# Up stage of a product-key expert layer: one fp32 product against three fp16 products, with both tables split in stage 1

## The diff under test

Both tables are now split into two fp16 parts in stage 1 by VectorE, in eight groups for each half of the tokens: the up table in the first half (stored to DRAM and fetched again), the down table in the second, through one buffer. The plain fp32 `first_down` is gone, and only 6 of the 16 down steps of block 0 come before the fold of the keys, where all 16 did. In the loop, VectorE writes the products of a chunk of 16 tokens into a ring of 4 buffers; ScalarE copies a buffer to fp16, GpSimd subtracts that from the buffer to get the second fp16 part, and `up` makes three fp16 products out of the parts. A buffer of the ring is free when GpSimd has read it. `up` is no longer woven into `spread`; it comes behind both spreads of a block, and down steps stand between the spreads. A chunk of the mask holds 16 neighbouring tokens, where it held 8 of each half of the tile.

```diff
...
-TURN_FIRST, TURN_AT = 11, 5
-UP_EARLY, DOWN_AT = 18, 2
-UP_TURN = 1
-SIM_AT = 20
-UP_FIRST = EB - 4
-SPLIT_FIRST = 8
+FOLD_AT, SIM_AT, TURN_FIRST = 6, 14, 7
+MID = EB // 2 - 1
+SHIFT, GROUP = 4, 4
+GROUPS = EB // GROUP
+RING = 4
...
-        up_w = carve(EB, DIM)
+        up_parts = carve(EB, 2, DIM, dt=F16)
         feat_parts = [carve(2, DC * GT, dt=F16)]
         res_row = [carve(DIM)]
+        ring = carve(RING, 512)
...
+            sp.wait_ge(s_split, GROUPS)
+            sp.dma_start(up_store, down_parts).then_inc(s_upst, 16)
+            store_rows(0, 2)
+            sp.wait_ge(s_upst, 16)
+            sp.dma_start(table_in, t["down"]).then_inc(s_tab, 16)
...
-            sp.dma_start(up_w, t["up"]).then_inc(s_up, 16)
+            sp.dma_start(up_parts, up_store).then_inc(s_up, 16)
...
+            def product_rests(i, par, r):
+                for ch in range(8):
+                    pool.wait_ge(s_hi, (2 * i + r) * 8 + ch + 1)
+                    at = r * P + ch * 16
+                    pool.tensor_tensor(act_parts[:, par, :, at:at + 16, 1],
+                                       ring[:, ch % RING, :].rearrange("p (b t) -> p b t", t=16),
+                                       act_parts[:, par, :, at:at + 16, 0], ALU.subtract).then_inc(s_lo, 1)
+            def block_rests(i, par, last=False):
+                product_rests(i, par, 0)
+                product_rests(i, par, 1)
+                if not last:
+                    split_features(i + 2, feat_parts[par], par)
...
+            def product_parts(i, par, r, first, end):
+                for ch in range(first, end):
+                    act.wait_ge(s_gf, (2 * i + r) * 8 + ch + 1 + 2)
+                    at = r * P + ch * 16
+                    nc.scalar.activation(act_parts[:, par, :, at:at + 16, 0],
+                                         ring[:, ch % RING, :].rearrange("p (b t) -> p b t", t=16),
+                                         ACT.Copy).then_inc(s_hi, 1)
...
+            split_features(feat_first, 0, 16)
+            split_features(feat_parts[1], 1, 16)
+            gelus(0, 0, 0, FOLD_AT)
             act.wait_ge(s_bpe, 2)
             nc.scalar.activation(w_sim[:, :, :].rearrange("p c n -> p (c n)"), folded, ACT.Copy,
                                  scale=1.0 / X_SCALE).then_inc(s_bact, 1)
+            gelus(0, 0, FOLD_AT, BQ)
...
+                other = 1 - par
+                product_parts(i, par, 0, 0, 4)
                 copy_turned(2 * i + 1)
+                gelus(i + 1, other, AHEAD, AHEAD + 1)
+                product_parts(i, par, 0, 4, 8)
+                gelus(i + 1, other, AHEAD + 1, MID)
+                product_parts(i, par, 1, 0, 4)
+                gelus(i + 1, other, MID, BQ)
+                product_parts(i, par, 1, 4, 8)
                 if loads is not None:
-                    split_features(i + 2, par, loads)
-                gelus(i + 1, 1 - par, AHEAD, AHEAD + TURN_AT, back)
+                    split_features(feat_parts[par], par, loads)
                 copy_turned(2 * i + 2)
-                gelus(i + 1, 1 - par, AHEAD + TURN_AT, BQ, back)
                 if loads is not None:
-                    gelus(i + 2, par, 0, AHEAD, back)
+                    gelus(i + 2, par, 0, AHEAD)
...
-            first_down(0, 0, 4, BQ)
+            down(0, feat_first, 2, FOLD_AT)
...
-            def spread(i, r, between=None):
-                for ch in range(PAIRS // 8):
+            def spread(i, r, first, end):
+                for ch in range(first, end):
                     if ch == 0:
                         pe.wait_ge(s_oh, 2 * i + r + 1)
                     pe.wait_ge(s_gf, (2 * i + r) * 8 + ch + 1)
                         ins = nc.tensor.matmul(o, hot_a[:, tt, :], hot_b_lo[:, tt, :],
                                                start=False, stop=True)
                     ins.then_inc(s_g, 1)
-                    if between and ch % 2:
-                        up(*between[:3], between[3] + ch // 2, between[3] + ch // 2 + 1)
-            def up(i, par, r, first, end):
-                if first == 0:
-                    pe.wait_ge(s_gf, (2 * i + r) * 8 + 8 + 2)
-                    pe.wait_ge(s_of, 2 * i + r + 2)
-                for b in range(first, end):
-                    ins = nc.tensor.matmul(ps[:, 7, r * DIM:(r + 1) * DIM], acts[:, par, b, r * P:(r + 1) * P],
-                                           up_w[:, b, :], start=(b == 0), stop=(b == EB - 1))
-                if end == EB:
-                    ins.then_inc(s_o, 1)
+            def up(i, par, r):
+                pe.wait_ge(s_lo, (2 * i + r) * 8 + 8 + RING)
+                pe.wait_ge(s_of, 2 * i + r + 2)
+                for b in range(EB):
+                    for n, (x, w) in enumerate(((0, 0), (0, 1), (1, 0))):
+                        ins = nc.tensor.matmul(ps[:, 7, r * DIM:(r + 1) * DIM],
+                                               act_parts[:, par, b, r * P:(r + 1) * P, x],
+                                               up_parts[:, b, w, :], start=(b == 0 and n == 0),
+                                               stop=(b == EB - 1 and n == 2))
+                ins.then_inc(s_o, 1)
...
             sim(0, 0, [0])
-            pe.wait_ge(s_split, 2 * SPLIT_FIRST)
-            pe.wait_ge(s_fsplit, 1)
-            down(1, 1, 0, 1)
+            down(0, feat_first, FOLD_AT, SIM_AT)
             sim(0, 0, [1])
-            down(1, 1, 1, SPLIT_FIRST)
-            first_down(1, 1, SPLIT_FIRST, TURN_FIRST)
+            down(0, feat_first, SIM_AT, BQ)
+            pe.wait_ge(s_fsplit, 2)
+            down(1, feat_parts[1], 0, TURN_FIRST)
             turn_picks(0, 0)
-            first_down(1, 1, TURN_FIRST, BQ)
-            spread(0, 0)
+            down(1, feat_parts[1], TURN_FIRST, BQ)
+            def block_tail(i, par):
+                other = 1 - par
+                up(i, par, 0)
+                sim(i + 1, other, [1])
+                up(i, par, 1)
+                turn_picks(i + 1, 0)
+                pe.wait_ge(s_fsplit, i + 3)
+                down(i + 2, feat_parts[par], 0, AHEAD)
+                sim(i + 2, par, [0])
+            spread(0, 0, 0, 4)
+            turn_picks(0, 1)
+            spread(0, 0, 4, 8)
+            sim(1, 1, [0])
+            spread(0, 1, 0, 8)
             pe.wait_ge(s_up, 16)
-            up(0, 0, 0, 0, UP_TURN)
-            turn_picks(0, 1)
-            up(0, 0, 0, UP_TURN, UP_FIRST)
-            sim(1, 1, [0])
-            spread(0, 1, (0, 0, 0, UP_FIRST))
-            up(0, 0, 1, 0, SIM_AT)
-            sim(1, 1, [1])
-            up(0, 0, 1, SIM_AT, UP_FIRST)
-            pe.wait_ge(s_fsplit, 2)
-            pe.wait_ge(s_split, EB)
-            down(2, 0, 0, TURN_AT)
-            turn_picks(1, 0)
-            down(2, 0, TURN_AT, AHEAD)
-            def full_block(i, par, more):
-                other = 1 - par
-                spread(i, 0, (i - 1, other, 1, UP_FIRST))
+            block_tail(0, 0)
...
+            def two_spreads(i, other):
+                parts = feat_parts[other]
+                spread(i, 0, 0, 4)
                 turn_picks(i, 1)
-                up(i, par, 0, 0, UP_EARLY)
-                sim(i + 1, other, [0])
-                spread(i, 1, (i, par, 0, UP_EARLY))
-                up(i, par, 0, UP_EARLY + 4, EB)
-                sim(i + 1, other, [1])
-                down(i + 1, other, AHEAD, AHEAD + DOWN_AT)
-                up(i, par, 1, 0, UP_FIRST)
-                down(i + 1, other, AHEAD + DOWN_AT, AHEAD + TURN_AT)
-                turn_picks(i + 1, 0)
-                down(i + 1, other, AHEAD + TURN_AT, BQ)
-                if more:
-                    pe.wait_ge(s_fsplit, i + 2)
-                    down(i + 2, par, 0, AHEAD)
+                down(i + 1, parts, AHEAD, AHEAD + 1)
+                spread(i, 0, 4, 8)
+                down(i + 1, parts, AHEAD + 1, MID)
+                spread(i, 1, 0, 4)
+                down(i + 1, parts, MID, BQ)
+                spread(i, 1, 4, 8)
             with pe.Fori(1, NBLK - 2, 2) as i:
                 for n in range(2):
-                    full_block(i + n, 1 - n, True)
-            full_block(NBLK - 2, 1, False)
+                    two_spreads(i + n, n)
+                    block_tail(i + n, 1 - n)
...
+                def split_table(g):
+                    b = EB - GROUP * (g + 1)
+                    src = table_in[:, b:b + GROUP, :]
+                    link(V.tensor_scalar(down_parts[:, b:b + GROUP, 0, :], src, table_scale[:, 0:1], None, ALU.mult))
+                    V.scalar_tensor_tensor(out=down_parts[:, b:b + GROUP, 1, :], in0=src,
+                                           scalar=table_scale[:, 0:1], in1=down_parts[:, b:b + GROUP, 0, :],
+                                           op0=ALU.mult, op1=ALU.subtract).then_inc(s_split, 1)
...
+                        if k == 1:
+                            dve.wait_ge(s_tab, hf * 16 + 16)
```

(66 more changed lines are left out.)

178 lines of the change are left out of this document (84 added, 94 removed).

## The computation

```python
q = (q - mean) * jax.lax.rsqrt(var + BN_EPS) * bn_gamma + bn_beta   # over all tokens
sim = jnp.einsum('pbnhd,hkpd->pbnhk', q, keys)
sx, ix = jax.lax.top_k(sim[0], TOPK)
sy, iy = jax.lax.top_k(sim[1], TOPK)
all_scores = (sx[..., :, None] + sy[..., None, :]).reshape(b, n, H, TOPK * TOPK)
scores, pk = jax.lax.top_k(all_scores, TOPK)
...
wd = down_embed[indices]
wu = up_embed[indices]
h = gelu_new(jnp.einsum('bnd,bnhkd->bnhk', x, wd))
h = jax.nn.softmax(scores, axis=-1) * h
out = jnp.einsum('bnhk,bnhkd->bnd', h, wu)
```

## The kernel as it stood

| what | value |
|---|---|
| median of three runs | 982.22 us |
| the profiled execution's own time | 979.85 us |
| its span | 978.0 us |
| TensorE matmul busy | 892.9 us (91%) |
| VectorE busy | 723.4 us (74%) |
| GpSimd busy | 290.6 us (30%) |
| ScalarE busy | 210.6 us (22%) |
| chain that ended last, by engine | PE 63%, DVE 19%, issue 10%, POOL 4%, ACT 2% |

### One profiled run, no edit

How to read it: one execution, slowest core, us unless ns; L and a number is a source line. 1 busy time by engine, 2 the same in 40 slices (tenths; PEclk the granted TensorE clock), 3 DMA queues, 4 the chain that set the end, 5 groups by cost and what they waited for, 6 DMA issues and landing times.

```text
span 978.0 us, 17652 instructions
## 1 busy us (share of the span) xinstructions
PE 892.9 (91%) x6518; PEld 717.4 (73%) x6518; DVE 723.4 (74%) x2379; ACT 210.6 (22%) x356; POOL 290.6 (30%) x115
## 2 busy tenths in 40 slices
PE   7989999899989976976999998998998999999788
PEld 5657788577778766755687786887887886886677
DVE  2763316534335698988999997998988998999982
ACT  0342312433212231330021040040040140220200
POOL 0123021122201046581171351350441531711700
PEclk9999999999999997997999999999999999999989
DMA  9800110000050400000000000000000000000000
GB/s 346 369 1 0 49 49 0 0 0 20 28 178 1 194 1 2 11 1 22 12 1 23 13 2 23 13 1 23 12 4 23 12 7 18 12 12 12 1 12 12
DMA packets 13954, 37.18 MB, mean 38 GB/s; under 512 B 1840, under 2 KB 10672, under 8 KB 12592
## 3 DMA queue, kind: packets, MB, share of 16 engines
q1 hardware_dynamic: 12864, 35.66, 9.8%
q10 hardware_dynamic: 1008, 0.42, 0.2%
HBM read 28.99 MB, written 7.08 MB: 37 GB/s over the span
## 4 chain that ended last, share of the span: by engine, by line
PE 63%; DVE 19%; issue 10%; POOL 4%; ACT 2%; DMA 0%; POOLq 0%; ACTq 0%; SPq 0%; DVEq 0%
PE ps L892 15%; PE ps L778 13%; PE ps L731 10%; PE ps L749 7%; PE ps L877 4%; PE ps L879 3%; DVE arena L1242 3%; PE ps L790 3%; DVE arena L1240 3%; DVE arena L1243 3%; PE ps L853 2%; DVE arena L1241 2%; POOL down_w L504 2%; PE ps L710 2%; PE ps L818 1%
## 5 line engine op out<-in xcount | busy, mean ns | idle before, releaser
L892 PE MATMUL ps<-arena 128*128 128x256 f32 x1152 | 272.4, 387 | 5.5 <-DVE arena L1259 4.7
L892 PEld LDWEIGHTS ps<-arena 128*128 128x128 f32 x1152 | 213.5, 192 | 33.8 <-DVE arena L1253 7.1
L491 POOL TENSOR_TENSOR exps<-row_exp,exps_in 128x64 f32<-128x64 f32 x18 | 189.8, 10547 | 1.4
L778 PE MATMUL ps<-arena,down_w 128*128 128x256 f16 x1440 | 163.0, 274 | 0.0
L778 PEld LDWEIGHTS ps<-arena,down_w 128*128 128x128 f16 x1440 | 141.8, 98 | 22.9 <-issue 5.1
L602 ACT ACTIVATE arena<-ps,act_scale 128x512 f32<-128x512 f32 x120 | 82.4, 687 | 331.1 <-PE ps L778 330.5
L877 PE MATMUL ps<-arena 128*128 128x64 f16 x1152 | 88.4, 201 | 51.4 <-DVE arena L1243 41.4
L877 PEld LDWEIGHTS ps<-arena 128*128 128x128 f16 x1152 | 79.5, 103 | 69.9 <-issue 36.1
L1253 DVE TENSOR_TENSOR arena<-arena,ps 128x512 f32<-128x512 f32 x144 | 93.3, 684 | 32.2 <-PE ps L879 31.4
L731 PE MATMUL ps<-arena 128*128 128x384 f32 x336 | 111.4, 487 | 4.4 <-ACT arena L556 4.4
L731 PEld LDWEIGHTS ps<-arena 128*128 128x128 f32 x336 | 62.6, 190 | 47.1 <-ACT arena L556 6.8
(11 more groups left out here) (128 smaller groups left out, 1017.4 us busy)
## 6 DMA issues: line engine op xcount, KB each, us to landing
arena<-in_patches SPq DMA_DIRECT2D x4, 1152.0 KB, 13.6
down_w<-in_down SPq DMA_DIRECT2D x1, 4096.0 KB, 32.0
arena<-in_up SPq DMA_DIRECT2D x1, 4096.0 KB, 12.2
arena<-in_patches SPq DMA_DIRECT2D x6, 384.0 KB, 15.3
resid_dram<-arena SPq DMA_DIRECT2D x6, 384.0 KB, 2.6
feat_dram<-arena SPq DMA_DIRECT2D x6, 384.0 KB, 2.8
feat<-feat_dram SPq DMA_DIRECT2D x9, 256.0 KB, 3.1
arena<-resid_dram SPq DMA_DIRECT2D x18, 128.0 KB, 2.1
```

Source lines behind the costliest of these rows:

```text
L491: pool.tensor_tensor(exps[:, :], row_exp[:, :], exps_in[:, :], ALU.pow).then_inc(s_e, 1)
L778: ins = nc.tensor.matmul(ps[:, q % 2, b * GT:(b + 1) * GT], down_parts[:, 2 * q + b, w, c * EA:(c + 1) * EA], feat_parts[par][:, x, c * GT ...
L892: ins = nc.tensor.matmul(ps[:, 7, r * DIM:(r + 1) * DIM], acts[:, par, b, r * P:(r + 1) * P], up_w[:, b, :], start=(b == 0), stop=(b == EB ...
```

## On the chip

Slower: a run takes 4.6% more time than it did.

The changed kernel takes 1028.63 us in the median of four runs (1022.13 to 1033.21), against 982.48 us before (four runs, 981.24 to 984.9). The ratio is 1.0462, with a 95% interval of 1.0388 to 1.0535. The profiled run took 1032.71 us, with a span of 1030.9 us and a mean granted clock of 0.916 (before: 979.85 us, 978.0 us, 0.976). The four times lie in two groups, 1022.1 and 1024.6 us, and 1032.7 and 1033.2 us; the profiled run belongs to the second.

The account below looks back on a forecast made before the run. Stage 2 was taken as bound by TensorE and VectorE at once, with VectorE's busy time the remaining floor. From 982 us, plus 22 for the loop, minus 28 for the start, plus 0, came 976 us, range 950 to 1010.

Parts of the forecast that it names:

- VectorE's list of work in the loop stays the same: Stage 2 loop: VectorE's work is unchanged, so its 62 us busy in a block of about 68 us remains the floor.
- TensorE's relief, 8.5 us a block: Up products: three fp16 products at 0.340 us replace fp32 at 0.473 us, saving TensorE about 77 us over 576 products.
- A tile's products take 8 to 9 us because the ring is full: Loop: later chunks wait for GpSimd to empty a buffer, stretching a 7.0 us tile; 17 to 34 us over 8.5 blocks.
- The start gives 20 to 28 us: Ahead of the loop: six down steps (8 us) replace sixteen (30 us), VectorE's splitting goes; key scores 20 to 28 us sooner.
- Splitting both tables in stage 1 costs 0 to 8 us: Stage 1: the table splitting falls mostly into VectorE's idle time and costs 0 to 8 us.
- The end is about even: Kernel's end: 15 us of up products against four GpSimd chunks and 11 us, so about no change.
- The strongest way to the other side: Loop: GpSimd needs 2.64 us a chunk, a tile takes 12 to 13 us, a block 11 us more; near 1045 us.
- The sum itself: Whole kernel: 982 us, plus 22 for the loop, minus 28 for the start, plus 0, makes 976 us.

Follow-up runs that it names:

- the start alone: The change's part ahead of the loop, with 8 down steps ahead of the fold, on the loop of the kernel before: 960.57 us, ratio 0.9798.

## Afterwards

### Why the prediction was wrong

The prediction was 976 us with a range of 950 to 1010 us; the kernel took 1028.63 us against 982.48 us before. The main cause is that GpSimd's new subtractions and VectorE's one-hot operations hold each other up: with the subtractions cut to 1/32 and nothing else changed, the loop (from the first to the last key scores) took 601.0 us in place of 628.1 us, and VectorE's busy time in it 524.8 us in place of 551.0 us; the same subtractions put beside the old loop, with nobody waiting for them, cost 24 us (984.35 us against 960.57 us). A second cause, of nearly the same size once the first is taken away, is the new order of TensorE's work, by which the mask comes late: with GpSimd's work cut, putting the down steps behind the mask stages took another 22.6 us off the loop.

- **"VectorE's list of work in the loop stays the same", so its busy time remains the floor.** This is the step that failed. The list stayed, the durations did not. Beside GpSimd the three one-hot operations took 2.90, 5.38 and 3.35 us in place of 2.29, 4.42 and 2.28 us; over the loop VectorE's busy time rose from 524.1 to 551.0 us. So the loop, for which the sum had put 22 us, came out 54.4 us longer. (VectorE's product also took 0.746 us in place of 0.684 us, 8 us over the loop; in the old loop this cost nothing, as the wait for the mask shrank by as much.) The prediction had seen GpSimd's subtraction range from 1.15 to 3.04 us in the kernel before and used that only to price GpSimd. The same rows said that something held it up, and whoever is held up by an engine can hold that engine up as well. The trace of the kernel before shows that side too. The third of the three one-hot operations took 2.28 us in the median, but 3.24 us in all six cases in which it met one of GpSimd's subtractions of features:

```profile
L1242 DVE TENSOR_TENSOR arena<-arena,turned x18: 2282/2284/3245, 363.9 to 949.7; 128x4096 f16<-128x4096 f16 x18
```

- **TensorE's relief, 8.5 us a block, is worth nothing by itself.** Right, and measured: the up products took 9.0 us a block less ((272.4 - 191.6)/9), and the kernel before with 15 of 32 up products left out took 985.94 us, not less. It is even a small loss: the less busy TensorE was granted 0.91 of its clock in the middle of the loop where it had 0.99, and VectorE waited 46.8 us before its products in place of 32.2 us.
- **A tile's products take 8 to 9 us because the ring is full.** The size came near by luck (VectorE's waiting before the products and their own length grew by 37 us over the loop, where 17 to 34 us were forecast); the mechanism was wrong: of 60.2 us of waiting in the whole kernel, 3.8 us ended with GpSimd and 46.1 us with TensorE, which turned the next picks and made a down step between the halves of a mask stage. The prediction put that new order at nothing. With GpSimd's work cut, moving the down steps behind the mask stages took the loop from 601.0 to 578.4 us; with GpSimd's work in place the same move gave only 6.9 us, and VectorE's waiting for the ring rose from 3.8 to 12.8 us.
- **The start gives 20 to 28 us.** The mechanism was right and the term half lost: the first key scores came 12.1 us sooner in the profiled run. The fold of the keys began 22 us sooner, but in this run its granted clock fell to 0.5 behind a wait of 0.95 us, and it and the first scores lasted 10 us longer; in four other profiled runs with the same start and the same wait the clock stayed at 1.0. With two more down steps ahead of the fold the clock stayed at 1.0, the first key scores came 20.1 us sooner than before, and the times of four runs lay within 1 us of each other; that start alone on the old loop gave 960.57 us.
- **Splitting both tables in stage 1 costs 0 to 8 us.** Right: the work behind stage 1 began at 272.88 us against 272.41 us.
- **The end is about even.** It took 10.6 us more. The last block's two up stages (10.64 us each) both follow the last mask stage, which the prediction overlooked; putting one ahead of it did not help (the end took 85.5 us in place of 82.1 us), since GpSimd's parts were late and the mask then came 8.67 us late.
- **The strongest way to the other side**, GpSimd at 2.64 us a subtraction and 1045 us, came close to the time by luck: a subtraction took 1.29 us in the median, and the cost fell on VectorE.
- **The sum itself** took the good end of two of its ranges (28 us of 20 to 28 for the start, nothing of 0 to 8 for the splitting) and less than the middle of the third (22 us of 17 to 34 for the loop). With the middles it would have been about 988 us.

The sum of the loop: +54.4 us, of which 27.1 us went when GpSimd's work was cut, another 22.6 us when TensorE's down steps were then moved (in that run two more down steps also stood ahead of the fold; alone they changed the loop by 3.6 us), and 4.7 us are left, about what two loops with the same blocks differ by. The shares depend on the order in which they are taken away (GpSimd's work is worth 39.8 us when the down steps are moved first), since each of the two hides part of the other.

### What to carry to other kernels

Before work is given to an idle GpSimd, look at what VectorE does in the same microseconds: where GpSimd's instructions of one line vary by a factor of two, see whether they and VectorE's hold each other up, because the price of more of them is then paid by both engines, also where nobody waits for the result. When two engines are both over 90% busy in a loop, relief of one alone may buy nothing: here the loop of the kernel before took 585.6 us with 15 of 32 up products left out, and 573.7 us with all of them. A change of several parts can hold a good one: the start alone, with two more down steps ahead of the fold, made this kernel 2% faster (ratio 0.9798, 0.9773 to 0.9824), while the whole made it 4.6% slower.

### What the runs showed of the hardware

- VectorE's operations on two SBUF inputs and GpSimd's subtractions take turns by whole instructions. A subtraction of 16 elements that takes 0.22 us took 2.02 us and ended with the VectorE operation that had begun 0.35 us before it, in all nine blocks; three VectorE operations of fp16 from two SBUF inputs were lengthened by 0.61, 0.96 and 1.07 us, less than one subtraction (1.29 us) each. VectorE's products, which read one input from PSUM, kept their 0.746 us beside the same subtractions. GpSimd's exponentials (10.55 us, two inputs of 128x64 fp32 in SBUF) are an exception: beside them the same one-hot operations kept their 2.29 and 4.42 us in all eight cases of the changed kernel. The Trainium skill, "SBUF — State Buffer", section "Who interferes with whom", says that VectorE and GpSimd share a pair of SBUF ports under an exclusive lock, that a VectorE instruction with two SBUF inputs contends with a GpSimd instruction that reads SBUF, and that one with at most one SBUF input, outside the two-port modes, does not. For GpSimd's subtractions the trace agrees on all three; for its exponentials it shows no contention (4.42 us beside them), and why was not settled.
- TensorE's granted clock fell to 0.5 in the fold behind a wait of 0.95 us in two profiled runs (64 records in 11.67 and 11.65 us) and stayed at 1.0 behind the same wait in four (7.36 us); with two more down steps in that wait it stayed at 1.0 (7.26 us), and the times of four runs lay within 1 us of each other. Why the clock fell in some runs only, and then stayed low through 20 us of work without a gap (298.8 to 319.3 us), was not settled.
- A scaled product of 128x512 with one input from PSUM takes VectorE 0.744 us, a plain one 0.684 us.
